# A vision tower with slice attention and experts: the patch embedding with streamed patches, the expert's bias from the accumulator, and the output in blocks of 96 rows

## The chip, the cores and the metric

One core of one Trainium2 chip. The time is the device time of one execution of the program in microseconds. The kernel before takes 7582.57 us (median of 3 runs, 7580.26 to 7588.63).

## The reference, cut to what matters

128 images. A patch embedding (768 values a patch, 196 patches), 4 layers of attention and MLP, a last norm, one more token in front (198 tokens of 128 channels), slice attention, and a block of experts. The change touches the first and the last of these.

```python
patches = x.reshape(B, 3, GRID, P, GRID, P).transpose(0, 2, 4, 1, 3, 5).reshape(B, NPATCH, 3 * P * P)
tok = patches @ conv_w + conv_b                       # 196 x 768 times 768 x 128, for each image
h = jnp.concatenate([cls, tok], axis=1) + pos_embed
...                                                   # 4 layers, the norm, slice attention
xn = layernorm(h)                                     # no weights
scores = softmax(mean(xn, axis=1) @ Wg + bg)          # 16 experts
idx = argmax(scores); gate = scores[idx]              # one expert an image
h = h + gate * (xn @ We[idx] + be[idx])
```

## The kernel before, in words

All tokens stay on the chip for the whole program: `H` holds two tiles of 99 rows an image (an even tile, tokens 2 to 100 of the output, and an odd one, with 97 patches, the class token at row 97 and the added token at row 98). A pair is two images, so four tiles; there are 64 pairs. Each engine has its own program in this order, and counters (semaphores) join them; nothing is put in order by a scheduler.

**Embedding** (TensorE L1264 to L1274). For each image, 12 matmuls in f32: a patch chunk (99 or 97 columns) is the stationary operand and `wc` (128 columns) is moved through it, 6 chunks for each of 2 tiles. The trace has two records for an f32 matmul, so 24 an image. VectorE adds positions and bias into `H` (L608, L610). SyncE loads the patches of an image in one DMA of 588 KB into one of four buffers in `U` (L351), as soon as the matmuls have left that buffer.

**Gate** (64 pairs). VectorE computes the statistics and keeps them in `mvall` and `rall`, GpSimd takes the inverse root (L482) and subtracts the mean (L583), ScalarE scales (L1247), TensorE sums over rows (L1667). Then a short chain of small operations picks expert and gate of all images (L1020 to L1037), with a one-hot matmul that gives the gated bias row of each image, `gbe`. Gate, expert number and `gbe` go to DRAM and come back (SyncE L430 to L438).

**Experts** (64 pairs). VectorE normalises four tiles into the one buffer `z` (L1045, `renorm`); TensorE transposes them (L1687, `turn`); ScalarE copies the result to `zT` (L1257); TensorE reads the expert's number of each image into a register (L1694) and multiplies by that expert's weights, 4 matmuls a pair, 8 records (L1696, `expert`); GpSimd adds the gated bias row `GB` to `H` (L592), and VectorE forms gate times product plus `H` in the buffer `OB` (L1056, `gated`). SyncE loads `GB` for a pair (L438) and stores it with four DMAs: 99 rows of two images (L446), 97 rows (L447), and one row twice (L448, L449). `OB` and `GB` have two buffers each, and `gated` waits until the stores of two pairs ago have landed.

## Time and profile before

| | us |
|---|---|
| median of the runs | 7582.57 |
| the profiled execution, its own time | 7589.94 |
| its span on the core | 7588.1 |

Busy shares of the span: TensorE 90%, VectorE 74%, ScalarE 56%, GpSimd 33%. The granted clock of TensorE is 0.931 of full on average. Four stretches matter for the change: 19 to 357 us (embedding), 7014 to 7182 (gate), 7182 to 7201 (gate and expert number through DRAM), 7201 to 7588 (experts). A busy share says how much an engine works, not that it bounds a stretch: that is read from the waits and the chain of each stretch.

### The profile page before, as it was taken

To read this page: it belongs to the slowest core of one execution; us is meant where nothing else is said; L and a number is where in the kernel's file an instruction comes from. 1 tells how busy PE (TensorE), PEld (TensorE's weight loads), DVE (VectorE), ACT (ScalarE), POOL (GpSimd) and SP (SyncE) were. 2 spreads that over 40 slices of the span, in tenths; PEclk is the share of its full clock that TensorE was granted. 3 is DMA by queue.
4 is the path that set the end of the run, shared out by engine and by line. 5 is a ranking of instruction groups with operands and counts; after the bars stand their busy time and mean duration, and the time that the engine had idled before them with its cause. 6 is when DMAs were issued, how large, how long until landed. Compare 5 with 4: busy or idle time off the path is not lost.

```text
span 7588.1 us, 211891 instructions
## 1 busy us (share of the span) xinstructions
PE 6817.8 (90%) x62893; PEld 5226.2 (69%) x62894; DVE 5619.5 (74%) x18268; ACT 4213.3 (56%) x8643; POOL 2498.7 (33%) x2251
## 2 busy tenths in 40 slices
PE   8999999998999999899999989999999069999654
PEld 8877777676777776677777667777767058887633
DVE  1278888787888877788888778888878878887544
ACT  0067766665776665567676657667766035554400
POOL 0022222263222225422222352222226744443622
PEclk9999999999999999999999999999999579999555
DMA  6644444303444440244444114444420000000011
GB/s 217 202 124 118 118 120 120 84 0 98 118 118 119 120 114 2 63 119 119 119 118 118 34 30 119 118 119 119 119 65 0 12 0 0 0 0 0 2 51 50
DMA packets 565778, 623.12 MB, mean 82 GB/s; under 512 B 84150, under 2 KB 515814, under 8 KB 565670
## 3 DMA queue, kind: packets, MB, share of 16 engines
q1 hardware_dynamic: 565670, 621.82, 29.2%
q8 instruction: 51, 0.84, 0.1%
q14 instruction: 57, 0.47, 0.0%
HBM read 400.77 MB, written 220.66 MB: 82 GB/s over the span
## 4 chain that ended last, share of the span: by engine, by line
PE 73%; DVE 8%; issue 7%; SPq 5%; ACT 4%; DVEq 1%; POOL 1%; DMA 1%; ACTq 0%; POOLq 0%
PE ps L1347 13%; PE ps L1322 11%; PE ps L1362 10%; PE ps L1469 5%; PE ps L1271 4%; DVE mx L704 4%; PE ps L1478 3%; PE ps L1395 3%; PE ps L1380 3%; PE ps L1294 3%; SPq L448 3%; PE ps L1289 2%; PE ps L1287 2%; ACT U L1173 2%; PE ps L1521 2%
## 5 line engine op out<-in xcount | busy, mean ns | idle before, releaser
L704 DVE TENSOR_REDUCE mx<-ps 99x2 f32<-99x394 f32 x4096 | 2260.2, 562 | 258.0 <-PE ps L1322 212.0
L1117 ACT ACTIVATE U<-ps 99x396 f32<-99x396 f32 x4096 | 1940.3, 500 | 719.7 <-PE ps L1347 698.8
L482 POOL TENSOR_TENSOR rstd<-ve,half 99x4 f32<-99x4 f32 x704 | 721.3, 1025 | 3796.4 <-DVE ve L675 3090.2
L1322 PE MATMUL ps<-QK 96*99 96x198 f32 x8192 | 1741.8, 295 | 59.4 <-DVE mx L704 37.0
L1322 PEld LDWEIGHTS ps<-QK 96*99 96x99 f32 x8192 | 1089.6, 167 | 671.1 <-issue 533.1
L1347 PE MATMUL ps<-QK 112*99 112x198 f32 x8192 | 1433.4, 277 | 19.4 <-ACT QK L1107 9.5
L1347 PEld LDWEIGHTS ps<-QK 112*99 112x99 f32 x8192 | 1020.7, 166 | 353.7 <-ACT U L1117 164.4
L1362 PE MATMUL ps<-U 99*32 99x198 f32 (+1 forms) x16384 | 1114.5, 344 | 0.7
L1107 ACT ACTIVATE QK<-ps 32x792 fp32r<-32x792 f32 x512 | 421.4, 823 | 422.0 <-PE ps L1335 422.0
L748 DVE TENSOR_TENSOR H<-H,ps 99x256 f32 (+1 forms) x512 | 215.7, 421 | 541.5 <-PE ps L1395 541.5
L1478 PE MATMUL ps<-w,U 128*99 128x128 f32 x4096 | 489.0, 273 | 0.0
L1362 PEld LDWEIGHTS ps<-U 99*32 99x32 f32 (+1 forms) x16384 | 322.9, 108 | 226.6 <-ACT U L1117 3.9
L1478 PEld LDWEIGHTS ps<-w,U 128*99 128x99 f32 x4096 | 456.2, 166 | 1.2 <-issue 0.7
L1469 PE MATMUL ps<-yT,w 128*128 128x396 f32 x1024 | 401.0, 515 | 58.3 <-ACT yT L1165 58.3
L627 DVE BATCH_NORM_STATS2 bnst<-H 99x6 f32 (+1 forms) x1792 | 388.7, 279 | 74.4 <-ACT x1e L1247 49.9
L1173 ACT ACTIVATE U<-ps,cols 128x396 f32<-128x396 f32 x512 | 288.2, 588 | 160.4 <-PE ps L1469 158.7
L1271 PE MATMUL ps<-wc,U 128*99 128x128 f32 (+1 forms) x3072 | 337.4, 273 | 19.1 <-POOL M L473 19.1
L654 DVE SCALAR_TENSOR_TENSOR parts<-ps,cols,parts 128x396 fp32r<-128x396 f32 x512 | 318.0, 621 | 46.6 <-ACT parts L1086 42.1
L1271 PEld LDWEIGHTS ps<-wc,U 128*99 128x99 f32 (+1 forms) x3072 | 337.2, 166 | 18.7 <-issue 18.7
L488 POOL TENSOR_TENSOR H<-H,fbrow 99x512 f32 (+1 forms) x256 | 325.0, 1270 | 70.8 <-DVE z L641 59.3
L488 POOL TENSOR_TENSOR H<-H,pbrow 99x512 f32 x256 | 329.5, 1287 | 39.9 <-POOL z L498 39.9
L641 DVE TENSOR_SCALAR z<-H,mv,rstd 99x128 f32 (+1 forms) x1024 | 285.8, 343 | 39.0 <-PE ps L1461 37.7
(171 smaller groups left out, 11290.6 us busy)
## 6 DMA issues: line engine op xcount, KB each, us to landing
parts_d<-parts SPq DMA_DIRECT2D x256, 792.0 KB, 3.3
QK<-parts_d SPq DMA_DIRECT2D x1536, 99.0 KB, 2.3
QK<-parts_d SPq DMA_DIRECT2D x3072, 49.5 KB, 2.1
U<-in_patches SPq DMA_DIRECT2D x128, 588.0 KB, 3.7
GB<-gbe_d SPq DMA_DIRECT2D x64, 99.0 KB
out_h<-OB SPq DMA_DIRECT2D x64, 99.0 KB
out_h<-OB SPq DMA_DIRECT2D x64, 97.0 KB
out_h<-OB SPq DMA_DIRECT2D x128, 1.0 KB
```

The source lines that it names most:

```text
L482: nc.gpsimd.tensor_tensor(rstd[:, b, :], ve[:, b, :], half[:, :], ALU.pow).then_inc(s_pw, 1)
L488: nc.gpsimd.tensor_tensor(H[:, ds(p * 4, 4), :], H[:, ds(p * 4, 4), :], row[:, :].unsqueeze(1).to_broadcast([TT, 4, DIM]), ALU.add).then_i ...
L704: nc.vector.reduce_max(mx[:, qt, 2 * t:2 * t + 2], bank(S_BANK + u % 2, TT, W2).rearrange("p (e m) -> p e m", e=2)[:, :, 0:VT], AX.X).then ...
L1107: nc.scalar.activation(QK[96:128, sb_, :, 0, sj * NT:(sj + 1) * NT], ps[96:128, R_BANK, 0:NT].unsqueeze(1).to_broadcast([32, 4, NT]), ACT. ...
L1117: nc.scalar.activation(PT[:, v % 4, :], bank(T_BANK + v % 2, TT, W2), ACT.Exp, scale=SCALE).then_inc(probs_ready, 1)
L1173: nc.scalar.activation(gT[:, b, c, :], bank(2 + c, 128, W2), ACT.Gelu, bias=cols[:, 6 + c:7 + c]).then_inc(mlp_gelu, 1)
L1271: last = nc.tensor.matmul(ps[0:rows, b, t * DIM:(t + 1) * DIM], patch[:, b, c, t * TT:t * TT + rows], wc[:, c, :], start=(c == 0), stop=(c ...
L1322: last = nc.tensor.matmul(ps[0:TT, S_BANK + u % 2, e * NT:(e + 1) * NT], QK[0:96, b, t, 0, jj * NT + qt * TT:jj * NT + (qt + 1) * TT], QK[ ...
L1347: last = nc.tensor.matmul(ps[0:TT, T_BANK + v % 2, e * NT:(e + 1) * NT], QK[0:112, sb_, t, 1 + e, sj * NT + kt * TT:sj * NT + (kt + 1) * T ...
L1362: last = nc.tensor.matmul(ps[32 * i:32 * i + 32, O_BANK, g * NT:(g + 1) * NT], Vx[0:K, vb, 2 * vj + kt, 4 * g + i, :], PT[0:K, 2 * (w % 2) ...
L1469: nc.tensor.matmul(bank(2 + c, 128, W2), w1[:, c * 128:(c + 1) * 128], yT[:, :], start=True, stop=True).then_inc(mlp_hidden, 1)
L1478: last = nc.tensor.matmul(ps[0:TT, 4 + b, t * DIM:(t + 1) * DIM], gT[:, b, c, t * TT:(t + 1) * TT], w2[:, c, :], start=(c == 0), stop=(c = ...
```

## The change

In the embedding `wc` becomes the stationary operand and the 196 patches of an image are moved: 6 matmuls an image, whose result stands with channels on the partitions. ScalarE copies it to SBUF (into `oraw`), and TensorE transposes it in two pieces, an image later. In the experts the bias of an expert comes from a matmul of two rows (its f32r part and the rest) by ones, into the accumulator in which the product is then summed; so `GB`, `gbe` and the one-hot chain go. The two rows are prepared by ScalarE ahead of its gate loop and by GpSimd behind its own. `renorm` is shared by VectorE (two tiles) and ScalarE (two tiles), in two buffers, and runs two pairs ahead. `gated` writes into `H` itself, so no store has to land for it. A pair is stored by two DMAs of 96 rows, and what is left of eight pairs by four DMAs.

```diff
--- before.py
+++ after.py
...
+        embT = oraw[:, :].rearrange("p (b t) -> p b t", b=2)
...
+        wo2 = sb("wo2", [SD, 2, SH, DIM])
+        woT, wvo = wo2[:, 0], wo2[:, 1]
...
+        bias2 = Lw[0:2, :, :, :].rearrange("p b t n -> p (b t n)").rearrange("p (e n) -> p e n", e=NE)
+        biasr = wo2[0:2, :, :, :].rearrange("p a h n -> p (a h) n").bitcast(f32r)
+        bpick = sb("bpick", [2, 2])
+        ones2 = sb("ones2", [2, TT], f32r)
...
+        zz = x1e[:, :, :, 0:DIM]
+        mrall = sb("mrall", [TT, 2 * IMGS])
...
+            sp.wait_ge(sl_added, START + NPAIR)
+            sp.dma_start(bias2, D["be"].unsqueeze(0).to_broadcast([2, NE, DIM])).then_inc(bias_in, 16)
+            sp.wait_ge(g_dv, 5)
             sp.dma_start(gate_d.rearrange("a n -> n a"), gate[:, :]).then_inc(g_out, 16)
             sp.dma_start(idx_d.rearrange("a n -> n a"), topi[:, 0:1]).then_inc(g_out, 16)
-            sp.dma_start(gbe_d, gbe[:, :]).then_inc(g_out, 16)
...
+            sp.wait_ge(g_out, 32)
             sp.dma_start(gateb[:, :], gate_d.to_broadcast([TT, IMGS])).then_inc(g_in, 16)
             sp.dma_start(idxrow[:, :], idx_d).then_inc(g_in, 16)
...
+            EVEN = 96
+            RUN = 8
+            def store(p):
                 sp.wait_ge(exp_added, START + p + 1)
...
+                hh = H[0:EVEN, ds(p * 4, 4), :].rearrange("p (i two) d -> p i two d", two=2)
                 dst = out[ds(p * 2, 2), :, :].rearrange("i t d -> t i d")
-                sp.dma_start(dst[2:2 + TT], ob[:, :, 0, :]).then_inc(o_out[b], 16)
-                sp.dma_start(dst[2 + TT:NT], ob[0:R_CLS, :, 1, :]).then_inc(o_out[b], 16)
-                sp.dma_start(dst[1:2], ob[R_CLS:R_CLS + 1, :, 1, :]).then_inc(o_out[b], 16)
-                sp.dma_start(dst[0:1], ob[R_OUT:R_OUT + 1, :, 1, :]).then_inc(o_out[b], 16)
...
+                sp.dma_start(dst[2:2 + EVEN], hh[:, :, 0, :]).then_inc(rows_out, 16)
+                sp.dma_start(dst[2 + TT:2 + TT + EVEN], hh[:, :, 1, :]).then_inc(rows_out, 16)
+            def store_rest(p0):
+                hh = H[:, ds(p0 * 4, 4 * RUN), :].rearrange("p (i two) d -> p i two d", two=2)
+                dst = out[ds(p0 * 2, 2 * RUN), :, :].rearrange("i t d -> t i d")
+                sp.dma_start(dst[2 + EVEN:2 + TT], hh[EVEN:TT, :, 0, :]).then_inc(rest_out, 16)
+                for at, row in ((NT - 1, R_CLS - 1), (1, R_CLS), (0, R_OUT)):
+                    sp.dma_start(dst[at:at + 1], hh[row:row + 1, :, 1, :]).then_inc(rest_out, 16)
+            with sp.Fori(0, NPAIR // RUN) as r:
+                for i in range(RUN):
+                    store(r * RUN + i)
+                store_rest(r * RUN)
+            sp.wait_ge(rows_out, 32 * NPAIR)
+            sp.wait_ge(rest_out, 64 * (NPAIR // RUN))
...
+            nc.gpsimd.memset(ones2[:, :].bitcast(f32), 1.0)
+            nc.gpsimd.tensor_copy(bpick[:, 0:1], ident[0:2, 1:2])
+            nc.gpsimd.tensor_tensor(bpick[:, 1:2], ident[0:2, 0:1], ident[0:2, 1:2], ALU.subtract).then_inc(w_pl, 1)
...
-                        last = nc.gpsimd.tensor_tensor(hh, hh, GB[:, b, i:i + 1, :].to_broadcast([TT, 2, DIM]), ALU.add)
...
+            pool.wait_ge(bias_high, 2)
+            nc.gpsimd.tensor_tensor(biasr, biasr.bitcast(f32), bias2, ALU.add).then_inc(bias_split, 1)
...
+                    dve.wait_ge(emb_turned, START + it * NBUF + b + 1)
+                    nc.vector.tensor_tensor(H[:, ds((it * NBUF + b) * 2, 1), :], ps[0:TT, 4 + b % 2:5 + b % 2, 0:DIM],
                                             addend[:, 0:1, :], ALU.add)
...
+                    nc.vector.tensor_tensor(H[0:R_CLS, ds((it * NBUF + b) * 2 + 1, 1), :],
+                                            ps[0:R_CLS, 4 + b % 2:5 + b % 2, DIM:2 * DIM],
                                             addend[0:R_CLS, 1:2, :], ALU.add).then_inc(embedded, 1)
...
+            nc.vector.scalar_tensor_tensor(out=mrall[:, :], in0=mvall[:, :], scalar=-1.0, in1=rall[:, :],
+                                           op0=ALU.mult, op1=ALU.mult)
...
             dve.wait_ge(g_act, 1)
             nc.vector.reciprocal(gate[:, :], lsum[:, :]).then_inc(g_dv, 1)
...
-                dve.wait_ge(exp_normedT, START + p)
...
-                    last = nc.vector.tensor_scalar(z[:, t, :], H[:, ds(p * 4 + t, 1), :].rearrange("p a d -> p (a d)"),
+            def renorm(p, b):
+                dve.wait_ge(exp_normedT, START + p - 1)
+                for t in range(2):
+                    last = nc.vector.tensor_scalar(zz[:, b, t, :], H[:, ds(p * 4 + t, 1), :].rearrange("p a d -> p (a d)"),
                                                    mvall[:, ds(p * 4 + t, 1)], rall[:, ds(p * 4 + t, 1)],
                                                    ALU.subtract, ALU.mult)
                 last.then_inc(exp_normed, 1)
...
+            def gated(p, b):
                 dve.wait_ge(exp_out, START + p + 1)
-                dve.wait_ge(exp_bias_in, START + p + 1)
-                dve.wait_ge(o_out[b], START + 64 * r)
                 for i in range(2):
+                    hh = H[:, ds(p * 4 + 2 * i, 2), :]
                     last = nc.vector.scalar_tensor_tensor(
-                        out=OB[:, b, 2 * i:2 * i + 2, :], in0=ps[0:TT, 2 + b, 2 * i * DIM:(2 * i + 2) * DIM].rearrange("p (t d) -> p t d", t=2),
...
+                        out=hh, in0=ps[0:TT, 2 + b, 2 * i * DIM:(2 * i + 2) * DIM].rearrange("p (t d) -> p t d", t=2),
+                        scalar=gateb[:, ds(p * 2 + i, 1)], in1=hh, op0=ALU.mult, op1=ALU.add)
                 last.then_inc(exp_added, 1)
...
+            renorm(0, 0)
+            renorm(1, 1)
             with dve.Fori(0, NPAIR // 2 - 1) as r:
                 for b in (0, 1):
...
+                    renorm(2 * r + b + 2, b)
+                    gated(2 * r + b, b)
+            gated(NPAIR - 2, 0)
+            gated(NPAIR - 1, 1)
...
+            with act.Fori(0, IMGS // NBUF) as it:
+                for b in range(NBUF):
+                    act.wait_ge(emb_done, it * NBUF + b + 1)
+                    act.wait_ge(emb_turned, START + it * NBUF + b - 1)
+                    nc.scalar.activation(embT[:, b % 2, 0:NPATCH], bank(b % 2, 128, NPATCH), ACT.Identity).then_inc(emb_copied, 1)
...
+            act.wait_ge(bias_in, 16)
+            act.wait_ge(w_pl, 2)
+            nc.scalar.activation(biasr, bias2, ACT.Identity).then_inc(bias_high, 1)
+            act.wait_ge(bias_high, 1)
+            nc.scalar.activation(biasr, biasr.bitcast(f32), ACT.Identity, scale=bpick[:, 1:2])
+            nc.scalar.activation(bias2, bias2, ACT.Identity, scale=bpick[:, 0:1]).then_inc(bias_high, 1)
...
+            act.wait_ge(g_dv, 5)
+            def renorm(p, b):
+                act.wait_ge(exp_normedT, START + p - 1)
+                for t in (2, 3):
+                    last = nc.scalar.activation(zz[:, b, t, :], H[:, ds(p * 4 + t, 1), :].rearrange("p a d -> p (a d)"),
+                                                ACT.Identity, bias=mrall[:, ds(p * 4 + t, 1)],
+                                                scale=rall[:, ds(p * 4 + t, 1)])
+                last.then_inc(exp_normed_act, 1)
+            def turned(p, b):
+                act.wait_ge(exp_normedT, START + p + 1)
+                act.wait_ge(exp_out, START + p - 1)
+                nc.scalar.activation(zT[:, b, :], bank(b, 128, W2), ACT.Identity).then_inc(exp_normedT_in, 1)
+            renorm(0, 0)
+            renorm(1, 1)
+            with act.Fori(0, NPAIR // 2 - 1) as r:
                 for b in (0, 1):
...
+                    turned(2 * r + b, b)
+                    renorm(2 * r + b + 2, b)
+            turned(NPAIR - 2, 0)
+            turned(NPAIR - 1, 1)
...
+            def emb(img, b, k):
+                pe.wait_ge(p_in[b], k)
+                pe.wait_ge(emb_copied, START + img - 1)
+                for c in range(KCH):
+                    last = nc.tensor.matmul(bank(b % 2, 128, NPATCH), wc[:, c, :], patch[:, b, c, :],
+                                            start=(c == 0), stop=(c == KCH - 1))
+                last.then_inc(emb_done, 1)
+            def emb_turn(img, b):
+                pe.wait_ge(emb_copied, START + img + 1)
+                pe.wait_ge(embedded, START + img - 1)
+                for t, rows in ((0, TT), (1, R_CLS)):
+                    last = nc.tensor.transpose(ps[0:rows, 4 + b % 2, t * DIM:(t + 1) * DIM],
+                                               embT[:, b % 2, t * TT:t * TT + rows], ident[:, :])
+                last.then_inc(emb_turned, 1)
+            emb(0, 0, 16)
+            for b in range(1, NBUF):
+                emb(b, b, 16)
+                emb_turn(b - 1, b - 1)
+            with pe.Fori(1, IMGS // NBUF) as it:
                 for b in range(NBUF):
...
-                            last = nc.tensor.matmul(ps[0:rows, b, t * DIM:(t + 1) * DIM],
-                                                    patch[:, b, c, t * TT:t * TT + rows], wc[:, c, :],
-                                                    start=(c == 0), stop=(c == KCH - 1))
...
+                    emb(it * NBUF + b, b, 16 * it + 16)
+                    emb_turn(it * NBUF + b - 1, (b - 1) % NBUF)
+            emb_turn(IMGS - 1, NBUF - 1)
...
-            nc.tensor.matmul(bank(3, IMGS, DIM), onehotT[:, :], be[:, :], start=True, stop=True).then_inc(g_pe, 1)
...
+            pe.wait_ge(bias_split, 1)
...
+                pe.wait_ge(exp_normed_act, START + p + 1)
                 pe.wait_ge(exp_normedT_in, START + p - 1)
                 for t in range(4):
-                    last = nc.tensor.transpose(ps[:, b, t * TT:(t + 1) * TT], z[:, t, :], ident[0:TT, 0:TT])
+                    last = nc.tensor.transpose(ps[:, b, t * TT:(t + 1) * TT], zz[:, b, t, :], ident[0:TT, 0:TT])
                 last.then_inc(exp_normedT, 1)
...
+                    nc.tensor.matmul(ps[0:TT, 2 + b, 2 * i * DIM:(2 * i + 2) * DIM].rearrange("p (t n) -> p t n", t=2),
+                                     ones2[:, :], biasr[:, ds(e, 1), :].to_broadcast([2, 2, DIM]), start=True, stop=False)
                     for t in (2 * i, 2 * i + 1):
                         last = nc.tensor.matmul(ps[0:TT, 2 + b, t * DIM:(t + 1) * DIM], zT[:, b, t * TT:(t + 1) * TT],
-                                                we[:, ds(e, 1), :].rearrange("p a n -> p (a n)"), start=True, stop=True)
+                                                we[:, ds(e, 1), :].rearrange("p a n -> p (a n)"), start=False, stop=t == 2 * i + 1)
                 last.then_inc(exp_out, 1)
             turn(0, 0)
+            turn(1, 1)
             with pe.Fori(0, NPAIR // 2 - 1) as r:
                 for b in (0, 1):
                     expert(2 * r + b, b)
-                    turn(2 * r + b + 1, 1 - b)
+                    turn(2 * r + b + 2, b)
             expert(NPAIR - 2, 0)
...
```

The embedding on TensorE, one image of the loop: before (`U` holds the patches, `wc` the weights), and after (`oraw` holds the copied result). An f32 matmul is one row here.

```order
L1264 ISA
L1268 ISA
L1271 MATMUL ps<-wc,U 99x128 x6
L1271 MATMUL ps<-wc,U 97x128 x6
L1268 REGISTER_ALU
```

```order
L1284 ISA
L1286 MATMUL ps<-U,wc 128x196 x6
L1291 REGISTER_ALU
L1292 REGISTER_ALU
L1294 MATMUL ps<-ident,oraw 99x128
L1294 MATMUL ps<-ident,oraw 97x128
```

Twelve matmuls of 128 columns became six of 196, and two transposes stand behind them, which wait for ScalarE.

The SyncE queue of the experts, one pair before, and after the last pair of eight with what follows it.

```order
L438 ISA
L438 DMA GB<-gbe_d 99x256
L446 ISA
L446 DMA out_h<-OB 99x2x128
L447 ISA
L447 DMA out_h<-OB 97x2x128
L448 ISA
L448 DMA out_h<-OB 2x1x128
L449 REGISTER_ALU
L449 DMA out_h<-OB 2x1x128
L456 REGISTER_ALU
```

```order
L448 ISA x2
L448 DMA out_h<-H 96x2x128
L449 ISA
L449 DMA out_h<-H 96x2x128
L455 ISA
L455 DMA out_h<-H 3x16x128
L457 ISA
L457 DMA out_h<-H 16x1x128
```

Five DMAs a pair became two, with four more behind every eighth pair.

TensorE in the experts, the second image of a pair and the transposes behind it, before and after (`idxrow` holds the expert numbers, `wo` the bias rows after the change, `x1e` the normalised tiles).

```order
L1694 TENSOR_LOAD idxrow
L1694 ISA x2
L1696 ISA
L1696 MATMUL ps<-we,zT 99x128 x2
L1684 REGISTER_ALU
L1685 REGISTER_ALU
L1687 MATMUL ps<-ident,z 128x99 x4
```

```order
L1720 TENSOR_LOAD idxrow
L1720 ISA x2
L1721 ISA
L1721 MATMUL ps<-wo,ones 99x256
L1724 REGISTER_ALU
L1724 MATMUL ps<-we,zT 99x128 x2
L1709 REGISTER_ALU
L1713 MATMUL ps<-ident,x1e 128x99 x4
```

One matmul of 256 columns joins each image, with one more register operation; the transposes are now those of two pairs ahead.

## Rows read from the trace of the kernel before

**Rows 1.** Stretches: PE, PEld, DVE, ACT, POOL busy, PEclk, DMA share, GB/s.

```profile
19.00:357.00 338.00, 337.43 (x3072) 337.22 (x3072) 63.05 (x260) 0.00 (x0) 0.42 (x1) 1.00 0.71 222
7014.00:7182.00 168.00, 118.49 (x510) 113.41 (x510) 108.13 (x769) 81.72 (x256) 129.10 (x128) 0.51 0.00 0
7182.00:7201.00 19.00, 2.61 (x10) 1.73 (x10) 2.58 (x13) 0.40 (x2) 0.00 (x0) 0.50 0.04 9
7201.00:7588.00 387.00, 193.58 (x768) 146.60 (x768) 165.75 (x383) 32.00 (x64) 90.07 (x128) 0.50 0.18 50
```

**Rows 2.** Chain of waits, 7200 to 7588 us, shares by line.

```profile
by line: SPq L448 52.4%; issue 12.0%; SPq L449 11.0%; SPq L438 6.8%; SPq L446 6.5%; SPq L447 4.8%; SPq L452 1.0%; DMA out_h<-OB 0.8%; PE ps L1696 0.5%; DMA idxrow<-idx_d 0.5%; SPq L456 0.3%; DVE OB L1056 0.3%; DVE z L1045 0.2%; PE ps L1687 
```

**Rows 3.** Timeline of the SyncE queue in one pair: start, us, line, DMA.

```profile
7309.45 0.31 SPq L446 DMA_DIRECT2D out_h<-OB  x1
7309.95 0.23 SPq L447 DMA_DIRECT2D out_h<-OB  x1
7310.37 3.27 SPq L448 DMA_DIRECT2D out_h<-OB  x1
```

**Rows 4.** Stretches: all embedding transfers, and 2 us inside the L448 issue.

```profile
50.00:350.00 300.00, 300.00 (x2750) 300.00 (x2749) 56.22 (x230) 0.00 (x0) 0.00 (x0) 1.00 0.73 230
7311.80:7313.80 2.00, 1.44 (x6) 0.84 (x5) 1.94 (x6) 0.00 (x0) 1.35 (x2) 0.50 0.07 19
```

**Rows 5.** Timeline of TensorE at full clock, transposes of `oraw`.

```profile
405.78 0.60 PE L1380 MATMUL ps<-ident,oraw 128*99 128x128 f32 x4
```

**Rows 6.** Groups by form: busy us, mean ns.

```profile
L1271 PE MATMUL ps<-wc,U 128*99 128x128 f32 x1536 | 190.0, 274 | 19.1 <-POOL M L473 19.1
L1135 ACT ACTIVATE onT<-ps 128x198 f32<-128x198 f32 x18 | 6.1, 340 | 0.0
L1212 ACT ACTIVATE Lw<-Lw 99x1024 f32<-99x1024 f32 x3 | 3.2, 1057 | 3.3 <-POOL Lw L559 3.3
```

**Rows 7.** Chain pieces at the first norm: a table load of ScalarE.

```profile
369.04 1.28 ACT L1081
```

**Rows 8.** DMA issues: count, KB each, median us to landing.

```profile
U<-in_patches SPq DMA_DIRECT2D x128, 588.0 KB, 3.7
```

**Rows 9.** Timeline where the gate stage begins.

```profile
7014.28 0.87 DVE L627 BATCH_NORM_STATS2 bnst<-H 99x6 f32<-99x128 f32 x4
7017.93 1.28 ACT L1247 ACTIVATE x1e<-x1e,rstd 99x128 f32<-99x128 f32 x4 [11.07 <-POOL x1e L583]
```

**Rows 10.** Timeline between gate and experts.

```profile
7185.11 0.16 DVE L1031 RECIPROCAL gate<-lsum 128x1 f32<-128x1 f32 x1 [0.28 <-ACT lge L1251]
7187.56 0.33 SPq L430 DMA_DIRECT2D gate_d<-gate  x1
7198.11 0.31 SPq L434 DMA_DIRECT2D gateb<-gate_d  x1
7200.55 1.12 DVE L1045 TENSOR_SCALAR z<-H,mvall,rall 99x128 f32<-99x128 f32 x4 [13.02 <-DMA idxrow<-idx_d]
```

**Rows 11.** Timeline of the experts, the steps of a pair.

```profile
7303.01 0.50 ACT L1257 ACTIVATE zT<-ps 128x396 f32<-128x396 f32 x1 [4.96 <-PE ps L1687]
7304.55 2.04 PE L1696 MATMUL ps<-we,zT 128*99 x8 [1.66 <-issue]
7305.40 0.88 DVE L1056 SCALAR_TENSOR_TENSOR OB<-ps,gateb,H 99x256 f32<-99x256 f32 x2 [3.48 <-DMA out_h<-OB]
7308.26 0.92 PE L1687 MATMUL ps<-ident,z 99*128 99x99 f32 x4 [1.67 <-DVE z L1045]
```

**Rows 12.** TensorE at full clock, f32r scores of 198 columns: timeline, and group of the page.

```profile
405.15 0.61 PE L1347 MATMUL ps<-QK 112*99 112x198 f32 x4
...
L1347 PE MATMUL ps<-QK 112*99 112x198 f32 x8192 | 1433.4, 277 | 19.4 <-ACT QK L1107 9.5
```

**Rows 13.** Stretches where the clock rose.

```profile
395.00:400.00 5.00, 5.00 (x37) 3.75 (x38) 2.84 (x8) 3.26 (x7) 0.00 (x0) 0.67 0.63 144
400.00:405.00 5.00, 5.00 (x52) 3.30 (x44) 3.94 (x11) 3.00 (x6) 0.00 (x0) 1.00 0.51 187
```

98 lines of the change are left out of this document (13 added, 85 removed).

## The prediction

> **What bounds the kernel now.** I read the page first: TensorE is 90% busy, which is a mean over stages, so the stretches that the change touches come next, one by one [rows 1]. In the embedding TensorE is busy 337.43 of 338 us at full clock, while the transfers keep the DMA engines at 0.73 and VectorE is nearly free [rows 1, 4]: TensorE bounds it, and every nanosecond taken off a matmul shortens the program. In the experts it is 193.58 of 387 us at a clock of 0.50, VectorE 165.75, GpSimd 90.07, ScalarE 32.00, and the DMA share is 0.18: no engine is full. The chain of waits says who is late: it runs through SyncE's queue nearly all the way, L448 alone 52.4% [rows 2]. L448 sends one row of two images, 1 KB, and takes 3.27 us to be issued, while L446 and L447 with 99 and 97 rows before it took 0.31 and 0.23 us [rows 3]. So it waits for what was sent ahead of it. Inside that issue the DMA share is 0.07, about one engine of sixteen (0.0625) [rows 4]: the 97 rows of two images go out on a single engine. The end of the program is set by this queue, 387 / 64 = 6.0 us a pair. The attention, MLP and slice stages between (357 to 7014 us) are not changed.
>
> The Trainium skill says where this comes from ("DMA: Bandwidth & Descriptors", the section on why a DMA increments its semaphore by 16): a DMA runs on the largest number of engines up to 16 that divides its slowest dimension, so 97 rows use 1, 99 use 11 and 96 use 16. The trace agrees for the 97 rows, with the share of 0.07.
>
> **Embedding.** Removed: 24 records an image of 128 columns, 337.43 / 3072 = 0.110 us each [rows 1], 2.636 us an image. Added: 12 records of 196 columns. By columns that is 0.110 x 196 / 128 = 0.168 us, together 2.02 us. Two transposes of the shape of L1380 (stationary 99 columns, 128 moved): four start and end in 0.60 us, one takes 0.27, so they follow each other at 0.11 us, together 0.22 [rows 5, 6]. An image costs 2.24 us, 128 of them 286.7, a gain of 50.7 us. What must hide: ScalarE's copy of 196 columns, 0.34 us [rows 6], and once in each loop of four images a table load of 1.28 us [rows 7] that now lies between the matmuls' end and the copy. 1.28 + 0.34 and some 0.2 for two semaphores are 1.8 us, and the next image's matmuls, which stand ahead of the transposes in TensorE's order, cover 2.02. If that cover fails by 0.2 us each fourth image, it costs 6 us. The transfers must bring 588 KB in 2.24 us, where they do it in 2.636 at a share of 0.73: the share becomes 0.73 x 2.636 / 2.24 = 0.86, below one, and a transfer lands 3.7 us after issue [rows 8] while its buffer is needed three images (6.7 us) later. VectorE's additions (two an image, as before) move from the matmuls to the transposes; at the end copy, transposes and additions follow the last image, about 1 us more. Bounds for the stage: gain 38 us (0.1 us lost an image) to 55. I take -51 + 1 = -50.
>
> **Gate.** ScalarE's loop now stands behind three activations of 2 x 2048 elements, which start when the bias has landed; that DMA is issued when slice attention ends, about 7014.3, as the first statistics start [rows 9]. Landing I take at 2.5 us (3.7, for 588 KB, is the upper bound [rows 8]). An activation of 1024 elements takes 1.06 us and one of 198 takes 0.34 [rows 6], so 2048 take about 2.0, three with their waits 6.3. ScalarE is free at 7023.1, and it started its loop at 7017.93 [rows 9]: 5.2 us late. GpSimd has two pairs ready by then, so one or two of it come back: +4 (3 to 7). Queued behind are TensorE's sums and, through them, all of the gate. GpSimd's last addition of 2048 elements lies beside the gate's way through DRAM, 19 us in which GpSimd does nothing before [rows 1]. There the one-hot chain goes: the stores were issued at 7187.56, and the reciprocal ended at 7185.27, so -2.3 us. The wait of 10.2 us until L434 [rows 10] covers the first two stores as well as `gbe`, and I leave it; at best it shrinks a little. Sum +2.
>
> **Experts.** The queue first: two issues of 0.31 and 0.23 us a pair, with their register operations 11.3% of 387 / 64 = 0.68 us [rows 2, 3]; four more behind eight pairs, under 0.3 us a pair. No `gated` waits for a landing. So the queue's 6.0 us become 1.0 and something else is late. The candidates, by pair:
>
> TensorE at clock 0.50: eight records in 2.04 us with one taking 0.42, so about 1.85 of array time; transposes 4 in 0.92, about 0.75 [rows 11]; two bias matmuls of 256 columns in f32r. Their form is not in the trace: f32r matmuls of 198 columns follow each other at (0.61 - 0.28) / 3 = 0.11 us at full clock [rows 12], so 0.14 each for 256, 0.28 at half; the f32 price of 0.110 x 2 per 128 columns gives 0.44 at full, 0.88 at half, as upper bound. I take the f32r row. Sum 3.15 us at half, 4.35 with the upper bound; half of it, 1.6, at full clock.
>
> TensorE's own sequencer: from the end of zT (7303.51) to the first matmul (7304.55) pass 1.04 us [rows 11], which is the register load with its checks; a pair has two, now with one more operation each, and the waits and branch: 2 x 1.04 + 0.3 to 0.4 = 2.4 us. This does not depend on the array's clock. TensorE runs ahead as far as this lets it.
>
> VectorE: `gated` 0.88, two tiles of `renorm` at 1.12 / 4 = 0.28 each [rows 10, 11], 1.44 plus waits, 1.6 us. ScalarE: 0.50 and two of about 0.3, 1.2 us. The loop over two pairs (product, `gated`, `renorm`, transposes, register loads, product) is about 0.1 + 0.88 + 0.56 + 0.2 + 2.2 + 0.55 = 4.5 us at full clock, 2.25 a pair.
>
> So a pair takes 2.4 us if the clock is full and 3.15 if it is half. Where TensorE was fully busy at half clock, it rose (5.00 of 5 us busy at 0.67, then 1.00) [rows 13], and at 3.15 us it would be full of work; at 2.4 us it has gaps of a third and may fall back. I take 2.65 for a mixture, with 2.2 and 3.5 for the ends; the 4.35 above needs both the half clock and the f32 price, and I leave it outside. 64 x 2.65 = 170, the first pair 4, and behind the last pair `gated`, six issues and a landing 5: 179 us against 387, a gain of 208 (150 to 237).
>
> **Sum.** The profiled execution: 7589.9 - 50 + 2 - 208 = 7334. It lies 7.4 us above the median of the runs, so 7326 us for the median. With the bounds of the terms (embedding +12 and -5, gate +3, experts +58 and -29), 7292 to 7399.
>
> **Rivals.**
> A. TensorE's clock stays half in the experts. For it: the stage before it and the whole of this stage stand at 0.50 [rows 1]. Against: the rise at 395 us [rows 13]. A pair takes 3.15 us: +32, 7358.
> The Trainium skill's "TensorE: Matmul & The Clock Gate", Part 4, says that transposes do not count as work that raises the clock; that would speak for A. No row here has transposes alone.
> B. The issue of 3.27 us is a price for rows sent, and not of one engine: 384 rows a pair, where there were 396. Against it: the share of 0.07. A pair takes 0.97 x 3.27 + 0.68 + 0.3 = 4.2 us: +97, 7423.
> C. The embedding doesn't gain, since the transfers or the copy hold it at 2.636 us: 7376. Against: the share of 0.73.
> D. Slower: in the embedding TensorE waits for the copy in each image and its clock falls to half. A record takes twice as long, 4.48 us an image, 573 us against 337: +236 where I count -51, so 7326 + 287 = 7613. It decides as soon as the gaps take the clock; the copy's way of 1.8 us against a cover of 2.02 is what speaks for it, 0.34 us in three of four images against it.
>
> **How the numbers follow.** Forecast 0.60, A 0.24, B 0.07, C 0.07, D 0.02. Forecast, A and C lie within 7285 to 7385, B and D outside; with waits that I don't see on both sides, that leaves about 2 in 10 out. Faster by over 0.2% (15 us, what this kernel's measurement can tell from no change): forecast, A, B and C hold 0.98, of which I give 0.01 to no change; slower: D, 0.02. So 0.97, 0.01, 0.02.
>
> **What would show it.** In the profile after: matmuls of the embedding at 0.168 us start to start, the stage ending near 307 us with a clock of 1.00 and a DMA share near 0.86; a first ScalarE scaling of the gate about 9 us after the stage's start; no issue over 0.5 us on SyncE in the experts, a chain there through TensorE, its issue and VectorE, and 2.2 to 3.2 us a pair. It would be wrong if a DMA issue in the experts still takes microseconds, if the product waits for `renorm` for more than half a microsecond, or if the embedding's transposes wait for ScalarE.

## The result and the profile after

The changed kernel takes 7409.37 us (median of 4 runs, 7402.89 to 7411.68), the kernel before on the same chip 7584.69. The ratio is 0.9768 (95% interval 0.9751 to 0.9785). The forecast was 7326 us, within 7285 to 7385: the direction was right, the gain was 175 us where the sum of the forecast had 256, and the time lies outside the range. The profiled execution of after took 7409.65 us at a span of 7407.9.

The stretches of after, the answers to [rows 1] (busy us of PE, PEld, DVE, ACT, POOL, then PEclk, DMA share, GB/s):

```profile
19.00:305.00 286.00, 285.02 (x1792) 284.50 (x1792) 63.09 (x260) 83.79 (x160) 0.95 (x1) 1.00 0.81 263
6969.00:7145.00 176.00, 119.84 (x516) 114.56 (x516) 113.24 (x776) 87.69 (x261) 133.53 (x129) 0.51 0.00 0
7157.00:7407.80 250.80, 242.22 (x896) 181.22 (x896) 91.72 (x256) 79.20 (x188) 0.00 (x0) 0.50 0.21 52
```

The embedding ends 52 us earlier, still at full clock. The experts take 251 us where they took 387, and TensorE is busy nearly all of it, at 0.50. The chain of waits there (7160 to 7407 us) no longer names SyncE, as it did in [rows 2]:

```profile
by line: PE ps L1724 57.2%; PE ps L1721 23.7%; PE ps L1713 16.6%; ACT zT L1266 0.2%; DVE H L1047 0.2%; DVEq L37 0.2%; issue 0.0%
```

L1724 are the products, L1721 the bias matmuls, L1713 the transposes. The waits of 7170 to 7400 us (us in total, times, longest) say the same from the other side, since both other engines wait for TensorE:

```profile
ACT zT L1266 <- PE ps L1713: 151.7, 60, 3.3
DVE H L1047 <- PE ps L1724: 136.7, 61, 2.7
```

One pair in the timeline of TensorE, and the two stores of a pair in SyncE's queue, which answer to [rows 3]:

```profile
7300.30 0.53 PE L1721 MATMUL ps<-wo,ones 2*99 x1
7300.76 1.18 PE L1724 MATMUL ps<-we,zT 128*99 x4
7301.86 0.53 PE L1721 MATMUL ps<-wo,ones 2*99 x1
7302.32 1.17 PE L1724 MATMUL ps<-we,zT 128*99 x4
7303.28 0.87 PE L1713 MATMUL ps<-ident,x1e 99*128 99x99 f32 x4
7304.08 0.53 PE L1721 MATMUL ps<-wo,ones 2*99 x1
```

```profile
7301.15 0.32 SPq L448 DMA_DIRECT2D out_h<-H  x1
7301.68 0.32 SPq L449 DMA_DIRECT2D out_h<-H  x1
```

A pair takes 7304.08 - 7300.30 = 3.78 us. From the start of a bias matmul to the first product pass 0.46 us. A product (two records) is paced at about 0.43 us and a transpose at 0.165: four and four are 2.37 us. The rest, 1.41 us or 0.71 for each bias matmul, is the price of the bias: 0.46 from its start to the first product, and some 0.25 of delay before its start and behind it.

The span shrank by 180.2 us. By place, with the starts of the rows below for after, and [rows 9, 10] for before (there the cast of `negsel`, the first work behind the embedding, stands at 357.20): embedding 305.00 - 357.20 = -52.2; the unchanged attention, MLP and slice stages 6664.2 for 6657.1, +7.1; the gate 175.9 for 170.8, +5.1; the way to the first renorm 11.85 for 15.44, -3.6; the experts 251.0 for 387.6, -136.6.

```profile
305.00 3.67 DVE L612 CAST QK<-negsel 32x1584 fp32r<-32x1584 f32 x4
...
6969.16 0.87 DVE L624 BATCH_NORM_STATS2 bnst<-H 99x6 f32<-99x128 f32 x4
...
7145.06 0.16 DVE L1030 RECIPROCAL gate<-lsum 128x1 f32<-128x1 f32 x1 [0.54 <-ACT lge L1252]
...
7156.91 1.12 DVE L1038 TENSOR_SCALAR x1e<-H,mvall,rall 99x128 f32<-99x128 f32 x4 [11.69 <-DMA idxrow<-idx_d]
```

### The profile page after: what moved, and what is told of

Its sections match the earlier page's. It is cut to its first block, busy times and chain, and to the rows that moved or that the text cites. A ratio compares the mean times of both kernels' runs of the same rounds, so it can differ in the third digit from the quotient of the medians.

```text
span 7407.9 us, 209581 instructions
## 1 busy us (share of the span) xinstructions
PE 6822.9 (92%) x61738; PEld 5215.7 (70%) x61739; DVE 5546.0 (75%) x18137; ACT 4360.8 (59%) x8934; POOL 2416.6 (33%) x2127
## 4 chain that ended last, share of the span: by engine, by line
PE 78%; DVE 9%; issue 6%; ACT 4%; DVEq 1%; POOL 1%; DMA 1%; SPq 1%; ACTq 0%; POOLq 0%
PE ps L1378 13%; PE ps L1353 12%; PE ps L1393 10%; PE ps L1500 5%; DVE mx L701 4%; PE ps L1286 3%; PE ps L1509 3%; PE ps L1426 3%; PE ps L1411 3%; PE ps L1325 3%; PE ps L1320 2%; PE ps L1318 2%; PE ps L1724 2%; ACT U L1168 2%; PE ps L1647 2%
## 5 line engine op out<-in xcount | busy, mean ns | idle before, releaser
L1411 PE MATMUL ps<-ident,oraw 128*99 128x128 f32 x2048 | 310.5, 273 | 2.5 <-ACT oraw L1119 2.5
L1426 PE MATMUL ps<-wpj,onT 128*99 128x128 f32 x2048 | 311.0, 274 | 1.7 <-ACT onT L1130 1.7
```

Source lines behind the costliest of these rows:

```text
L1411: last = nc.tensor.transpose(ps[0:TT, R_BANK, (2 * qt + g) * DIM:(2 * qt + g + 1) * DIM], oraw[:, g * NT + qt * TT:g * NT + (qt + 1) * TT] ...
L1426: last = nc.tensor.matmul(ps[0:TT, R_BANK, qt * DIM:(qt + 1) * DIM], onT[:, qt * TT:(qt + 1) * TT], wpj[:, :], start=True, stop=True)
```

## The experiments

Theory 1: the stream of the experts holds the clock at half, and it is the bias matmul in it that does so and that was priced too low. Rivals: the clock is a matter of what went before; the transposes hold it down; VectorE or the loop of waits bounds the pair. For each kernel the pace of a pair is (last start - first start) / 63 of ScalarE's copy into `zT`; in after:

```profile
L1266 ACT ACTIVATE zT<-ps x64: 486/500/500, 7158.7 to 7394.9; 128x396 f32<-128x396 f32 x64
```

That is 3.75 us (the columns: count, shortest, median and longest ns, first and last start). Kernels without a range below ran once. The widest range of one kernel here is 18 us over four runs (emb_only), and the differences that the argument rests on are 36 us and more, but for the 17 us of fastload.

### Is the bias the cause?

**no_bias**: after without the bias matmuls, so the expert bias is missing from its output.

```
-                    nc.tensor.matmul(... ones2[:, :], biasr[:, ds(e, 1), :] ..., start=True, stop=False)
-                    ... start=False, stop=t == 2 * i + 1)
+                    ... start=True, stop=True)
```

> The two bias matmuls of a pair are left out, so the expert bias is missing from the output; nothing else is changed. After takes 3.78 us a pair in the experts (L1721 at 7300.30, 7304.08, 7307.86), at a clock of 0.50, TensorE 97% busy. Theory W (TensorE's array is the bound and the bias is the term that was mis-sized): its array work falls to 4 x 0.165 + 8 x 0.213 = 2.37 us at half clock, and then its sequencer, two register loads of 1.04 us and waits, bounds a pair at 2.4: 64 x (3.78 - 2.4) = 88 us less, 7321. Rival L (the loop product, gated, renorm, transposes, product is the bound, TensorE only looks busy): a pair stays above 3.2 us and the time above 7370. If the clock rises to 1.00, a pair stays at 2.4 by the sequencer.

Measured: 7319.39 us (one run; before 7598.68). A pair takes (7306.8 - 7149.3) / 63 = 2.50 us. The stretches where the experts begin, and 7170 to 7300:

```profile
7145.00:7155.00 10.00, 5.52 (x27) 5.18 (x28) 3.12 (x10) 3.53 (x9) 0.00 (x0) 0.50 0.02 6
7155.00:7165.00 10.00, 6.96 (x49) 5.39 (x48) 5.74 (x16) 5.20 (x13) 0.00 (x0) 0.97 0.31 79
...
7170.00:7300.00 130.00, 93.68 (x625) 74.04 (x624) 74.23 (x207) 65.19 (x156) 0.00 (x0) 0.94 0.32 81
```

TensorE is less busy than in after, 72%, and has nearly the full clock. Theory W holds, and rival L falls: two of 14 records in each pair cost 90 us. The time doesn't say by itself whether the clock or the matmuls' own price took more of it. Nor are these matmuls the only way to half the clock: before, 50% busy in the experts, and before_96 below, 63% busy (176.46 of 280 us, 7200 to 7480), have none of them, and both stand at 0.50 there.

**warm**: after, with twelve long matmuls while the gate goes through DRAM.

```
             pe.wait_ge(bias_split, 1)
+            for k in range(12):
+                nc.tensor.matmul(bank(5, 128, 512), we[:, k, :], we[:, 0:4, :]..., start=True, stop=True)
```

> Twelve f32 matmuls of 128 rows and 512 columns are put on TensorE while the gate goes through DRAM, where TensorE does nothing; their result is not used. At 0.213 us per 128 columns at half clock they last about 10 us and end before or within 2 us after the first renorm. Theory H (the clock in the experts is a matter of history: it was low, and a stream that is once at full clock keeps it): the experts run at 1.00, the sequencer bounds a pair at 2.4 to 2.6 us, 7321 to 7335. Rival A (the stream of the experts itself holds the clock down): the clock is 1.00 at most for the first few pairs, then 0.50, a pair 3.78 us, and the time is 7400 to 7412.

Measured: 7407.83 us, a pair 3.75. The stretches before and in the experts, and TensorE's timeline between:

```profile
7146.00:7156.00 10.00, 7.10 (x17) 2.85 (x15) 0.48 (x2) 0.00 (x0) 0.00 (x0) 1.00 0.02 5
7157.00:7158.00 1.00, 0.26 (x4) 0.07 (x1) 0.61 (x2) 1.00 (x3) 0.00 (x0) 0.83 0.02 8
7158.00:7168.00 10.00, 9.41 (x34) 6.97 (x34) 2.87 (x8) 3.82 (x10) 0.00 (x0) 0.50 0.09 23
```

```profile
7156.23 1.03 PE L1715 MATMUL ps<-ident,x1e 99*128 99x99 f32 x8 [3.13 <-DMA idxrow<-idx_d]
7158.59 0.52 PE L1723 MATMUL ps<-wo,ones 2*99 x1 [1.33 <-ACT zT L1266]
```

The twelve matmuls did bring the clock to 1.00, but it fell again between 7157 and 7158 us, in the pauses while the first pairs get ready, before the first bias matmul at 7158.59. So this kernel does not show whether the stream would keep a full clock. What speaks against the history is no_bias: its experts begin at 0.50 as after's do, and the clock rises in them; here and in after it never does.

**turn_mm**: the transposes of the experts as ordinary matmuls.

```
-                    last = nc.tensor.transpose(ps[...], zz[:, b, t, :], ident[0:TT, 0:TT])
+                    last = nc.tensor.matmul(ps[...], zz[:, b, t, :], ident[0:TT, 0:TT], start=True, stop=True)
```

> The four transposes of a pair in the experts are written as ordinary f32 matmuls with the identity; the sums are the same. The Trainium skill's page TensorE: Matmul & The Clock Gate, Part 4, says that transposes do not count as work that raises the clock. If that is what holds the clock in the experts, it rises now: 4 of 14 records become work, a pair takes 2.4 us and the time is 7321. Rival: the clock stays at 0.50 and a pair at 3.78 us, 7410, since the matmuls of the identity take the place of transposes of 0.165 us at about the same price (99 columns of the identity, 0.165 us).

Measured: 7471.86 us, a pair (7457.1 - 7158.9) / 63 = 4.73 us, clock 0.50. The clock did not rise, so the rival's half of the expectation holds; its price does not: the four take eight records.

```profile
7302.25 1.87 PE L1713 MATMUL ps<-ident,x1e 99*128 99x99 f32 x8
```

The four have eight records in place of four and take about 1 us more a pair. The Trainium skill, "TensorE: Matmul & The Clock Gate", Part 4, says that a transpose doesn't count as busy time for the clock as a matmul does. This run cannot refute that; it shows that replacing the transposes did not raise the clock while the bias matmuls stayed (0.50), and no_bias shows that it rises with the transposes in place (0.94).

### What in the bias matmul?

**rows64** and **rows128**: the same bias matmul with 64 and 128 rows of weights in place of 2 (each row carries 1/32 or 1/64 of the high or low part, so the sum is the same).

```
-        bpick = sb("bpick", [2, 2])
-        ones2 = sb("ones2", [2, TT], f32r)
+        bpick = sb("bpick", [128, 2])
+        ones2 = sb("ones2", [128, TT], f32r)
...
-            sp.dma_start(bias2, D["be"].unsqueeze(0).to_broadcast([2, NE, DIM]))
+            sp.dma_start(bias2, D["be"].unsqueeze(0).to_broadcast([128, NE, DIM]))
...
-                                     ones2[:, :], biasr[:, ds(e, 1), :].to_broadcast([2, 2, DIM]), ...)
+                                     ones2[:, :], biasr[:, ds(e, 1), :].to_broadcast([128, 2, DIM]), ...)
```

> Without the bias matmuls the clock was about 0.95 in the experts and a pair took 2.5 us, though TensorE was only 71% busy; with them, and even after twelve long matmuls had brought it to 1.00, it fell to 0.50. Here each bias matmul has 64 rows of weights in place of 2: 32 rows with the high part divided by 32 and 32 rows with the low part divided by 32; the columns, the format and the number of matmuls are the same. Theory R (what holds the clock down is that these matmuls fill only two rows of the array): the clock rises to 1.00, the array needs less than 2.5 us a pair, the sequencer bounds it at 2.5 to 2.7: 7330 to 7340. Rival F (it is the format, or the restart of a group between the products, whatever the rows): clock 0.50, 3.78 us a pair, 7410.

> The same with 128 rows, 64 with the high part and 64 with the low part. Theory R: as with 64 rows or better, clock 1.00, 7330 to 7340; where 64 rows leave the clock at 0.50, this one raises it. Rival F: clock 0.50, 3.78 us a pair, 7410. In both the bias lands up to 5 us later, since it is written to more partitions (1 MB here), which moves the start of the gate by up to 3 us.

Measured: 7412.45 us with 64 rows, 7338.43 with 128; before 7588.54. The stretch 7170 to 7300 of both:

```profile
7170.00:7300.00 130.00, 130.00 (x481) 97.26 (x481) 49.56 (x140) 43.82 (x105) 0.00 (x0) 0.50 0.21 53
```

```profile
7170.00:7300.00 130.00, 91.88 (x669) 73.15 (x667) 68.78 (x192) 60.65 (x144) 0.00 (x0) 1.00 0.29 74
```

The number of these matmuls, their columns and their format are the same; with 128 rows the clock is 1.00 and a pair takes (7325.8 - 7155.5) / 63 = 2.70 us, with 64 rows 0.50 and 3.76. The expectation for 64 rows missed: theory R had a clock of 1.00 and 7330 to 7340 us there. The one for 128 rows had left this open ("where 64 rows leave the clock at 0.50, this one raises it"), and it held. So the clock goes with the number of rows, but not in proportion to it, and rival F, which has the rows play no part, falls. In the experts 64 x (3.75 - 2.70) = 67 us came back. The gate grew by 3 us (178.7 and 179.0 us for 175.9), as expected from the wider load of the bias, and the unchanged stages took 6657.6 us for 6664.2 in after, which makes up the 71 us.

A second thing changed with the 128 rows. With 2 and with 64 rows the load of the products' weights starts 0.45 to 0.46 us behind the start of the bias matmul, with its end; in rows128 it starts 0.09 us behind it (7300.41 for 7300.32), during the bias matmul. So the gap and the low clock went together, and this run alone does not tell whether the rows or the missing overlap hold the clock. bias_pair below has half the gaps and still 0.50, so fewer gaps alone did not raise it; beyond that the cause stays open.

**bias_f32**: the bias matmul in plain f32.

```
-                                     ones2[:, :], biasr[:, ds(e, 1), :]...
+                                     ones2[:, :].bitcast(f32), biasr[:, ds(e, 1), :].bitcast(f32)...
```

> The bias matmuls take the same two rows as plain f32, so no matmul of another number format stands between the f32 ones. In after the bias matmul holds the array 0.46 us until the next record, the first product behind it 0.33 where the others follow each other at 0.213, and the record ahead of it 0.35: 0.71 us for one bias matmul, 0.25 us of it beside its own 0.46. Theory S (the 0.25 us are the price of changing between the formats): the f32 form costs its columns, 256 / 128 x 0.213 = 0.43 and, if f32 moves four times for each column as the products do, nothing on top: 0.43 to 0.5 each, a pair 3.3 us, 7379. Theory G (the 0.25 us belong to the two-row group itself, whatever its format): 0.43 + 0.25 = 0.68 each or more, a pair 3.73 to 3.9 us, 7405 to 7420. If the f32 form counts as more work and the clock rises, a pair takes 2.4 us and the time is 7321.

Measured: 7488.77 us, a pair (7471.5 - 7155.9) / 63 = 5.01. Both theories' numbers missed (7379, and 7405 to 7420), through one error of counting: a product of 128 columns is two records, so 0.213 us is the price of half of it, and 256 columns in f32 cost 0.85 and not 0.43.

```profile
7301.52 1.17 PE L1721 MATMUL ps<-wo,ones 2*99 x2
7302.61 1.17 PE L1724 MATMUL ps<-we,zT 128*99 x4
```

From the bias matmul's start to the first product pass 1.09 us for 0.46, which is 0.63 more, three times 0.21. The format sets the columns' price, one unit of 0.21 for f32r and four for f32; the gaps are the same in both: beside its columns a bias matmul costs (5.01 - 2.37) / 2 - 0.85 = 0.47 us here and (3.75 - 2.37) / 2 - 0.21 = 0.48 in after. Theory S falls, theory G's mechanism stands.

**bias_pair**: after, both bias matmuls of a pair behind each other.

```
+                es = [pe.value_load(idxrow[0:1, ds(p * 2 + i, 1)], min_val=0, max_val=NE - 1) for i in range(2)]
+                for i, e in enumerate(es):
+                    nc.tensor.matmul(ps[0:TT, 2 + b + 2 * i, 0:2 * DIM]..., ones2[:, :], biasr[:, ds(e, 1), :]..., start=True, stop=False)
+                for i, e in enumerate(es):
+                    (the two products of image i)
```

> After, with the two bias matmuls of a pair behind each other: both register loads first, then both bias matmuls, then the four products (the two images' sums lie in two banks for it). Nothing is added or left out. A bias matmul costs 0.71 us in after, 0.21 of which are its 256 columns at half clock and some 0.45 gaps around it (L1721 starts 0.24 us after its predecessor should have made way, and the first product follows it late). Theory X (the gaps come from each change between the two-row weights and the products' weights): two changes a pair in place of four, 0.45 us less, 3.33 us a pair, 7381. Theory M (each bias matmul pays for itself, since its weights aren't loaded ahead, whatever stands before it): 3.78, 7410. If the register load ahead of it makes the gap, the first bias matmul waits for two loads and the second for none: 3.5 to 3.6.

Measured: 7373.24 us (before 7589.20), a pair (7359.4 - 7152.0) / 63 = 3.29 us, clock 0.50:

```profile
7303.21 0.74 PE L1721 MATMUL ps<-wo,ones 2*99 x2
7303.87 2.03 PE L1725 MATMUL ps<-we,zT 128*99 x8
```

0.46 us a pair are gone, as theory X said: the gaps come with each change between the two kinds of weights, there and back, and the second bias matmul behind the first costs about 0.2 us, which is its columns. In after a weight load of the bias starts together with its matmul (both at 7300.30), not during the matmul ahead of it. Why it doesn't start earlier the trace doesn't say; rows128 shows that the load behind it does when the bias has 128 rows too.

### What did the stores do?

**rows97**: after, but the second store of a pair has 97 rows.

```
-                sp.dma_start(dst[2 + TT:2 + TT + EVEN], hh[:, :, 1, :]).then_inc(rows_out, 16)
+                sp.dma_start(dst[2 + TT:NT], hc[:, :, 1, :]).then_inc(rows_out, 16)
```

> After, with one change: the second store of a pair takes 97 rows, as before, in place of 96; the others are as in after. Theory E (97 rows of two images go out on one engine): that store is short to issue, 0.25 us, but the next one waits behind it for about 3 us, as L448 did [rows 3]; in three issues a pair the queue then needs some 3.3 + 0.7 = 4.0 us, more than TensorE's 3.78, and the time is 7410 + 64 x 0.2 = 7425, up to 7440; the DMA share stays near 0.1 with one engine carrying most. If a queue can hold several such stores, the stall is hidden and the time 7410. Rival B (the 3.27 us are a price of rows sent, 396 or 384): one row more of two images changes nothing, no issue over 0.5 us, 7410.

Measured: 7482.49 us, 73 more than after. The queue:

```profile
7199.53 4.48 SPq L448 DMA_DIRECT2D out_h<-H  x1
7204.23 0.25 SPq L450 DMA_DIRECT2D out_h<-H  x1
7204.86 4.01 SPq L448 DMA_DIRECT2D out_h<-H  x1
```

One row more of two images, and the issue behind it takes 4.0 us. Rival B falls. Inside the stall the DMA share is 0.07 (7205.30 to 7208.50, 22 GB/s), as it was in [rows 4], so the reading of one busy engine holds. The stall is longer than the 3.27 us of [rows 3] that I used, so the queue needs 4.86 us a pair (7204.86 to 7209.72) and the time went 40 us past the upper end of the expectation. TensorE keeps its 3.75 us, and the last copy into `zT` starts at 7383.9; the end, at 7480.7, waits for the queue.

**before_96**: the kernel before, only the stores cut at 96 rows.

```
-                sp.dma_start(dst[2:2 + TT], ob[:, :, 0, :]) ... (four stores: 99, 97, 1 and 1 rows)
+                sp.dma_start(dst[2:98], ob[0:96, :, 0, :]) ... (six: 96, 96, 3, 1, 1 and 1 rows)
```

> The kernel before, with one change: its stores go out as blocks of 96 rows, two a pair, and four small ones (3, 1, 1 and 1 rows), in place of 99, 97, 1 and 1. Embedding, order of the experts, the bias by GpSimd and the output buffers stay. Theory E (one engine carries the 97 rows): no issue of 3 us is left; the queue has six stores and one load of about 0.3 us, 2.3 to 2.6 us a pair. VectorE is next, with four tiles of renorm in 1.62 us where GpSimd works beside them and gated 0.88: 2.5 us, and with its waits for the transposes and the product 3.0 (2.6 to 3.4). 7590 - 387 + 64 x 3.0 + 6 = 7401 (7375 to 7425): this part alone would then give as much as the whole change did in the experts. Rival: a pair stays near 6 us, since the landing of six stores frees the buffer no earlier: 7550 or more.

Measured: 7501.03 us (before 7589.27); a pair (7486.2 - 7195.7) / 63 = 4.61. No issue takes 3 us any more, and yet the queue bounds the stage:

```profile
7299.77 0.33 SPq L446 DMA_DIRECT2D out_h<-OB  x1
...
7301.23 0.63 SPq L449 DMA_DIRECT2D out_h<-OB  x1
7302.06 0.62 SPq L450 DMA_DIRECT2D out_h<-OB  x1
7302.87 0.60 SPq L451 DMA_DIRECT2D out_h<-OB  x1
7304.04 0.34 SPq L438 DMA_DIRECT2D GB<-gbe_d  x1
```

The stores of one row take 0.6 us, not 0.3, and with the operations between, the queue needs 4.6 us. The expectation of 7401 missed by 100 us, since it priced seven issues at 0.3. The trace of before had the dearer price already: one pair's L449 takes 0.62 us (at 7313.84), and [rows 2] gives that line 11.0%. The blocks of 96 rows gave 88 us here. That the change sends the odd rows once in eight pairs is a part of its own: by estimate, this queue without its load of `GB` (0.34 us and the gap of 0.23 behind it) would still need about 4.0 us a pair, more than TensorE's 3.75.

### The embedding and the unchanged stages

**emb_only**: the kernel before with the new embedding (its hunks on ScalarE, VectorE and TensorE as in the change).

> The kernel before with the new embedding alone. By the two traces the embedding ended 52.2 us earlier (305.00 for 357.20 at the cast of negsel), and all else is as before: 7585 - 52 = 7533, ratio 0.993. If the 7 us that the unchanged stages between took longer in after come from the new embedding (another state in which it leaves the engines and the clock), the time is 7540; if they are scatter from run to run, as a difference of 10.7 us between two kernels with the same code there suggests, the median is 7528 to 7538 with as much scatter as the kernel before has.

Measured: 7542.46 us (4 runs, 7536.09 to 7554.35), ratio 0.9935 (0.9917 to 0.9952), which is 36 to 63 us less. The 52.2 us of the embedding are inside it, and the median is 47 us below before's: it lies near the expectation's 7540, where the 7 us belong to the new embedding, and above the 7528 to 7538 for scatter. The unchanged stages between took, from the cast of `negsel` to the first statistics of the gate, 6657.1 and 6650.5 us in the two profiles with the old embedding, and in the thirteen with the new one 6651.3 to 6673.9, on average 6660, after itself 6664.2. rows97 has the same instructions as after up to there:

```profile
304.89 3.67 DVE L613 CAST QK<-negsel 32x1584 fp32r<-32x1584 f32 x4
...
6958.50 0.87 DVE L625 BATCH_NORM_STATS2 bnst<-H 99x6 f32<-99x128 f32 x4
```

It took 6653.6 us, 10.6 less. So the +7.1 us of after are no more than the scatter between executions of one code. That some of them belong to the new embedding is neither shown nor excluded: the median of emb_only and the average of 6660 speak for it, with only two profiles on the other side.

### A version that beats both

**pool_bias**: after with the bias given back to GpSimd (four buffers `GB` in place of two), so that TensorE has no bias matmul.

```
-            pool.wait_ge(bias_high, 2)
-            nc.gpsimd.tensor_tensor(biasr, biasr.bitcast(f32), bias2, ALU.add).then_inc(bias_split, 1)
+            with pool.Fori(0, NPAIR // 4) as r:
+                for b in range(4):
+                    (waits for gb_in[b], exp_normed, exp_normed_act)
+                        last = nc.gpsimd.tensor_tensor(hh, hh, GB[:, b, i:i + 1, :].to_broadcast([TT, 2, DIM]), ALU.add)
```

> The new order of the experts, the joint renorm and the stores in blocks of 96 rows stay; the bias is again gathered for each image by a one-hot matmul, sent through DRAM, spread over 99 partitions (four buffers) and added to H by GpSimd, which is idle in this stage. TensorE then runs the same stream as the kernel without a bias, whose pair took 2.5 us: the gate starts 5 us earlier than in after, the one-hot chain costs up to 2 us that lie beside the way through DRAM, GpSimd needs 2 x 0.70 = 1.4 us a pair, ScalarE and VectorE as in after. Theory: 7319 - 5 + 2 = 7316, within 7305 to 7330, a ratio to before of 0.963 to 0.966. Rival: GpSimd and VectorE hold each other up, or the loads of the bias (one per pair, landing 2 us after issue) are late: a pair of 2.8 us or more, 7340 or more.

Measured: 7316.30 us (4 runs, 7311.16 to 7323.45), ratio 0.9638 (0.9622 to 0.9654), as forecast. A pair takes 2.49 us:

```profile
L1291 ACT ACTIVATE zT<-ps x64: 485/500/502, 7155.1 to 7311.9; 128x396 f32<-128x396 f32 x64
```

**noassert**: pool_bias with register loads without bounds.

```
-                    e = pe.value_load(idxrow[0:1, ds(p * 2 + i, 1)], min_val=0, max_val=NE - 1)
+                    e = pe.value_load(idxrow[0:1, ds(p * 2 + i, 1)])
```

> The kernel with the bias by GpSimd, whose register loads on TensorE now come without bounds (no limit of 0 and 15, so no operations that test it); the result is the same. In that kernel the products of the two images of a pair start 0.87 us apart (7162.08 and 7162.95), each behind a register load of its own, and TensorE's array is 72% busy. Theory Q (TensorE's sequencer bounds the experts): each load loses about 0.3 us of its 0.87, a pair goes from 2.5 to 1.9 us or to what comes next, VectorE with 0.88 + 0.6 to 0.8 and its waits, 1.7 to 2.0: 64 x 0.5 to 0.6 = 32 to 38 less, 7278 to 7290. Rival G (the loads only fill time in which TensorE waits for VectorE, GpSimd or the loads of the bias): 7305 to 7320.

Measured: 7325.50 us, ratio 0.9655 (0.9638 to 0.9672): no gain. The edit did not do what I said. The operations stayed, and one test per load came on top; the products of two images start 0.98 us apart (7204.82 and 7205.80) in place of 0.87. It supports neither Q nor G.

**fastload**: the loads with the range stated and the run-time test left out, which does remove two operations of each.

```
-                    e = pe.value_load(idxrow[0:1, ds(p * 2 + i, 1)], min_val=0, max_val=NE - 1)
+                    e = nc.values_load(idxrow[0:1, ds(p * 2 + i, 1)], engines=[mybir.EngineType.PE], min_val=0,
+                                       max_val=NE - 1, skip_runtime_bounds_check_because="max_index gives 0 to 15")
```

> The kernel with the bias by GpSimd, whose register loads on TensorE come without the test of their bounds: two of its operations (0.15 and 0.02 us, with the gaps behind them 0.28) are left out of each load; in noassert they stayed, one test came on top, the products of two images started 0.98 us apart in place of 0.87, and the time was 7325 for 7316. Theory Q (the sequencer bounds the experts): the products of two images start 0.6 us apart at best, where the array's own 0.43 us for them does not matter yet, a pair loses up to 0.56 us: 7316 - 36 = 7280, or 7290 if VectorE (0.88 + 0.6 and its waits, 1.7 to 2.1 us) comes first. Rival G (the loads only fill time in which TensorE waits for others): 7310 to 7320.

Measured: 7299.38 us (4 runs, 7296.54 to 7301.11), ratio 0.9618 (0.9602 to 0.9634).

```profile
L1291 ACT ACTIVATE zT<-ps x63: 483/500/502, 7150.4 to 7287.4; 128x396 f32<-128x396 f32 x63
```

```profile
7170.00:7280.00 110.00, 86.17 (x595) 66.28 (x596) 82.17 (x200) 63.13 (x150) 70.25 (x100) 0.98 0.50 135
```

This view starts at 7150 us and leaves the first copy out, so a pair takes 137.0 / 62 = 2.21 us, 0.28 less, where up to 0.56 was expected. The time missed both theories, 7280 to 7290 for Q and 7310 to 7320 for G. The 17 us say that the register loads were at least a part of the bound at 2.5 us, as theory Q has it; the clock was a little higher too, 0.98 for 0.93 in pool_bias. The rest is held, as the waits suggest, by VectorE, now 75% busy, whose renorm tiles take 455 ns beside GpSimd where they took 343 in after, and by the loads of the bias, for which GpSimd waits 16.6 us in this stretch. This is the fastest of the kernels here: 290 us below before and 110 below after.

## Why the prediction was wrong, point by point

**Experts: the step that failed.** The prediction took "2.65 for a mixture" of 2.4 us at full and 3.15 at half clock, 179 us for the stage; it took 251.0, 72 us more. Two terms of the sum share this. The clock: the mixture was wrong, it stays at 0.50 for all 64 pairs (rival A): 64 x (3.15 - 2.65) = 32 us. The price of the bias matmul: "0.28 at half", taken from the f32r row of [rows 12], measured 0.71 us each. That is 0.86 us more a pair, of which the products and transposes, measured 2.37 and taken as 2.60, gave 0.23 back: 64 x 0.63 = 40 us. The columns' price was near (bias_pair: about 0.2 us for the second, where the sum had 0.28); what was left out is a gap at each change between two-row weights and the others. The upper bound of the term, 0.88, held the measured 0.71, but I left the sum at half clock with it outside the range, as needing two things at once. Nearly that came: half the clock, and about 0.7 of the way from 0.28 to 0.88. The two are not independent: the bias matmul is what keeps the clock down in this stream (no_bias). rows128 shows how much hangs on it: with the clock at 1.00 and the gap behind the bias matmul gone, the same columns give 2.70 us a pair, 0.05 above the 2.65 of the forecast. The upper end of the range, 7385, was also lower than the 7399 that the prediction's own bounds add up to; the measured time lies above both.

Rival A had the clock right and its time wrong: it put 3.15 us a pair and 7358 us, 51 too few, since it took the same price for the bias matmul. It was given 0.24 with [rows 13] against it. That row has a stream without two-row weights in it; it says what such a stream gets and nothing of one with them. The question to ask was which instruction of the new stream no row showed at full clock.

**Experts: what held.** The stall of 3.27 us came from the store of 97 rows, at a DMA share of one engine, and rival B fell (rows97). The sequencer's 2.4 us: 2.50 without the bias matmuls, and 2.21 with shorter loads. Without the bias matmuls the stage took 170.1 us (7147.51 to 7317.6) and the program 7319.

**Embedding.** -52.2 us for -50, by the cast of `negsel`. Twelve matmuls start to start and two transposes repeat every 2.21 us, for 2.24. The table load is hidden, as worked out: it ends at 200.83, the copy follows, and the transposes start with the matmuls' end.

```profile
199.49 2.16 PE L1286 MATMUL ps<-U,wc 128*128 128x196 f32 x12
199.54 1.28 ACT L1070 ACT_TABLE_LOAD   x1 [1.86 <-PE ps L1286]
...
200.83 0.33 ACT L1070 ACTIVATE oraw<-ps 128x196 f32<-128x196 f32 x1
...
201.48 0.38 PE L1294 MATMUL ps<-ident,oraw 128*99 128x128 f32 x2
```

The DMA share rose to 0.81 (0.86 forecast). Rivals C and D fell.

**Gate.** +5.1 for +4. The bias lands 2.0 us after its issue and the three activations take 1.9 to 2.0 us each, so ScalarE starts its loop at 6976.93, 7.8 us into the stage; I had 9. About 1 us at the end was not foreseen: `mrall` on VectorE, which holds up `means` (the last sum ends at 7141.74, `means` starts at 7142.82).

```profile
7138.12 4.49 POOL L590 TENSOR_TENSOR wo<-wo,Lw 2x2048 fp32r<-2x2048 f32 x1
...
7138.29 4.61 DVE L1017 SCALAR_TENSOR_TENSOR mrall<-mvall,rall 99x256 f32<-99x256 f32 x1
...
7142.82 0.28 DVE L1020 TENSOR_SCALAR means<-ps 128x128 f32<-128x128 f32 x1
```

I had put GpSimd's addition beside the way through DRAM, but it starts as soon as GpSimd is free, next to `mrall`. In pool_bias, which has neither that addition nor the three activations, `mrall` takes 0.42 us, and the gate (6970.65 to 7141.30) 170.65 us, as before the change:

```profile
7135.64 0.42 DVE L1040 SCALAR_TENSOR_TENSOR mrall<-mvall,rall 99x256 f32<-99x256 f32 x1
```

**Way to the first renorm.** -3.6 for -2.3: the two stores landed 7.9 us after the first's issue (7145.25, next queue entry 7153.16), where the three before took 10.6 (7187.56 to 7198.11). Of these 2.6 us the loads behind them gave 1.3 back: from the first load's issue to the first renorm pass 3.75 us for 2.44.

**The sum of the misses.** For the profiled execution the prediction had 7334 us, and it took 7409.65: +71 from the experts, +7 from the unchanged stages, -2 from the embedding and -0.5 from the gate with its way. The median missed by 83 and not by 76, since 7.4 us were taken off for the profiled execution of before, and that of after stands at its median.

## What to carry to other kernels

When an instruction of a new kind joins a stream that bounds the time, price what it does to its neighbours: a change of the weights' shape and back, and the clock of all that stand beside it. Two small matmuls a pair cost 90 us here, and an engine that was idle took over their work in pool_bias at 7316 us, where the kernel without any bias took 7319. A stall that goes uncovers the next bound at once, so its price must be worked out with the same care as the stall; and where two unlikely terms have a common cause, their product is no chance.

## What the runs showed of the hardware

- With a bias matmul of two rows for each image, among f32 ones of 99 to 128 rows, the granted clock stood at 0.50 with TensorE fully busy; with 64 rows it stayed at 0.50, with 128 rows it was 1.00 at 71% busy, and without the matmul 0.94 at 72%. A clock that twelve matmuls had brought to 1.00 fell to 0.50 in the second of two pauses, of 3.13 and 1.33 us, with eight transposes between them.
- Changing between these weights and the others costs about 0.45 to 0.48 us for there and back at half clock, in f32r as in f32. The next weights are loaded during a bias matmul of 128 rows (0.09 us behind its start), and only with the end of one of 2 or 64 rows (0.45 to 0.46 us).
- Behind a store of 97 rows of two images the next issue takes 3.3 us in before and 4.0 to 4.5 in rows97; behind 96 rows it takes 0.3. Stores of one row took 0.60 to 0.63 us each to issue in before_96.
- An operation of 256 elements on VectorE took 4.61 us beside one of GpSimd of 4.49 us, and 0.42 alone. In rows128 a copy of 4 elements took 5.46 us beside it, ended with it (7139.38 for 7139.35), and `mrall` behind it took 0.42.
